# Eight stages on one core: statistics beside the stages' work, normalisation shared by VectorE and ScalarE, sums by groups

### Which function is being tuned?

```python
def _layernorm(x, axis=-1, eps=1e-05):
    m = jnp.mean(x, axis=axis, keepdims=True)
    v = jnp.var(x, axis=axis, keepdims=True)
    return (x - m) / jnp.sqrt(v + eps)

x = x + _layernorm(_L0_attn_ref(_layernorm(x, axis=-1), ...), axis=-1)
...
x = x + _layernorm(_L3_ffn_ref(_layernorm(x, axis=-1), ...), axis=-1)
```

```python
def _rmsnorm(x, w):
    return x * jax.lax.rsqrt(jnp.mean(x * x, axis=-1, keepdims=True) + EPS) * w
```

### What was edited?

Statistics of y: `dve_see` puts the `bn_stats` of a part of y into VectorE's program of the stage, behind a wait for `y_out`: titan four tiles at each of three steps, split and mla two tiles at the end of seven `dve_tall` steps, linear two tiles at five batches, moe1 all (four behind each gathered group), mamba four tiles at three steps, gqa all (four behind each clip), layer0 none. The rest is taken at the stage's end.

The sum: `add_up` takes the place of `sum_up`. `dve_scales` makes scale (the inverse root) and shift (-mean times it, one operation more). ScalarE normalises y's tiles 4 to 15, VectorE 0 to 3. VectorE adds y to x by groups of four tiles, each behind its rows, and takes the statistics of x right behind each addition. GpSimd adds nothing any more. There is no second `mark_end` in a stage, so GpSimd, TensorE, ScalarE and SP go on into the next stage when the one before has ended.

The input: `normalise_x` makes groups 0 and 2 on VectorE, 1 and 3 on ScalarE. In gqa the root mean square is worked out from the variance: the mean of the squares of a normalised row is var / (var + eps), where r[4] holds var + eps. Its rows go from x to y at once, eight on each engine; xn itself is made afterwards by ScalarE (`xn_kept`), and Square, the reduction and 16 rows are gone, as is GpSimd's wait for the rows.

The output is stored in four transfers of 256 KB, each behind its group's addition.

```diff
@@ build @@
-            dve_normalise(M, M.x, M.xn, S("xn_done"))
+            normalise_x(M, name == "gqa")
             stage(M)
             M.mark_end()
-            sum_up(M, i == 0)
-            M.mark_end()
-        M.wait_ended(M.sp)
-        nc.sync.dma_start(dst, M.x).then_inc(out_sem, 16)
-        nc.sync.wait_ge(out_sem, 16)
+            add_up(M)
+        for g in range(GROUPS):
+            nc.sync.wait_ge(S("x_sum").sem, S("x_sum").base + g + 1)
+            tiles = slice(4 * g, 4 * g + 4)
+            nc.sync.dma_start(dst[:, tiles, :], M.x[:, tiles, :]).then_inc(out_sem, 16)
+        nc.sync.wait_ge(out_sem, 16 * GROUPS)
@@ new functions @@
+def dve_see(M, first, n, signal, k):
...
+    dve.wait_ge(signal, k)
+    for t in range(first, first + n):
+        nc.vector.bn_stats(st[:, t, :], M.y[:, t, :]).then_inc(dve.link(), 1)
+    M.seen = first + n
+
+def dve_scales(M, src, at, seen, done):
+    mean, var, rstd, room = dve_moments(M, [src[:, t, :] for t in range(TILES)], TILES, at, seen=seen)
+    dve_rsqrt(M, var, rstd, room)
+    M.dve.settle()
+    _, r = stats_room(M, at, TILES)
+    M.nc.vector.scalar_tensor_tensor(r[:, 1, :], mean, -1.0, rstd, ALU.mult, ALU.mult).then_inc(done.up(), 1)
+
+def act_rows_of(M, out, src, scale, shift, tiles, done):
+    for t in tiles:
+        last = M.nc.scalar.activation(out[:, t, :], src[:, t, :], ACT.Identity, bias=shift[:, t:t + 1], scale=scale[:, t:t + 1])
...
+def add_up(M):
...
+    dve_scales(M, M.y, Y_ROOM, M.seen, S("y_scaled"))
+    act.wait_ge(S("y_scaled"), 0)
+    act_rows_of(M, M.y, M.y, scale, shift, range(4, TILES), S("yn_act"))
+    dve.wait_ge(S("y_scaled"), 0)
+    dve_rows_of(M, M.y, M.y, scale, shift, range(4), S("yn_dve"))
...
+    for g in range(GROUPS):
+        tiles = slice(4 * g, 4 * g + 4)
+        if g:
+            dve.wait_ge(S("yn_act"), 4 * g - 1)
...
+        nc.vector.tensor_tensor(M.x[:, tiles, :], M.x[:, tiles, :], M.y[:, tiles, :], ALU.add).then_inc(S("x_sum").up(), 1)
+        dve.wait_ge(S("x_sum"), g)
+        for t in range(4 * g, 4 * g + 4):
+            nc.vector.bn_stats(st[:, t, :], M.x[:, t, :]).then_inc(dve.link(), 1)
+    M.seen_x = TILES
+
+def normalise_x(M, root):
...
+    dve_scales(M, M.x, X_ROOM, M.seen_x, S("x_scaled"))
...
+    if root:
...
+        stt(square, r[:, 4, :], -EPS, r[:, 5, :], ALU.add, ALU.mult).then_inc(dve.link(), 1)
+        dve.settle()
+        tt(square, square, r[:, 5, :], ALU.mult).then_inc(dve.link(), 1)
+        dve.settle()
+        ts(square, square, EPS, None, ALU.add).then_inc(dve.link(), 1)
+        dve_rsqrt(M, square, inverse, room)
+        dve.settle()
+        tt(scale2, r[:, 5, :], inverse, ALU.mult).then_inc(dve.link(), 1)
+        tt(shift2, r[:, 1, :], inverse, ALU.mult).then_inc(S("x_rooted").up(), 1)
+        scale, shift, out, done = scale2, shift2, M.y, S("x_rooted")
...
+    for g in range(GROUPS):
+        tiles = range(4 * g, 4 * g + 4)
+        if g % 2:
+            act_rows_of(M, out, M.x, scale, shift, tiles, S("xn_act"))
+        else:
+            dve_rows_of(M, out, M.x, scale, shift, tiles, S("xn_dve"))
+    if root:
+        act_rows_of(M, M.xn, M.x, r[:, 5, :], r[:, 1, :], range(TILES), S("xn_kept"))
@@ stages, one each @@
+            g = s - 4
+            if 0 <= g < GROUPS:
+                dve_see(M, 4 * g, 4, S("y_out"), g)
...
+def dve_see_batch(A, s):
+    b = A.out_of(s)
+    if A.ends and b is not None:
+        dve_see(A.M, 2 * b, 2, A.M.sig("y_out"), b)
```

More of the change, by code:

```diff
@@ L420, in dve_rsqrt, with stats_room, dve_moments @@
         nc.vector.scalar_tensor_tensor(y, t, 1.5, y, ALU.add, ALU.mult).then_inc(done.up() if done and i == 2 else dve.link(), 1)
[L423 removed]
+def stats_room(M, at, n):
+    return (M.stats[:, at:at + 6 * n].rearrange("p (t s) -> p t s", s=6),
+            M.stats[:, at + 6 * n:at + 12 * n].rearrange("p (k t) -> p k t", k=6))
+def dve_moments(M, tiles, n, at, done=None, seen=0):
     nc, dve = M.nc, M.dve
     tt, ts, stt = nc.vector.tensor_tensor, nc.vector.tensor_scalar, nc.vector.scalar_tensor_tensor
[L427 to L430 removed]
+    st, r = stats_room(M, at, n)
+    for i in range(seen, n):
+        nc.vector.bn_stats(st[:, i, :], tiles[i]).then_inc(dve.link(), 1)
     dve.settle()
@@ L441, in dve_moments @@
     return r[:, 0, :], r[:, 4, :], r[:, 5, :], r[:, 3, :]
-def dve_normalise(M, src, out, done):
+Y_ROOM, X_ROOM = 192, 0
+def dve_see(M, first, n, signal, k):
     nc, dve = M.nc, M.dve
-    mean, var, rstd, room = dve_moments(M, [src[:, t, :] for t in range(TILES)], TILES, 0)
-    dve_rsqrt(M, var, rstd, room)
-    dve.settle()
-    for t in range(TILES):
-        nc.vector.tensor_scalar(out[:, t, :], src[:, t, :], mean[:, t:t + 1], rstd[:, t:t + 1], ALU.subtract,
-                                ALU.mult).then_inc(done.up(), 1)
@@ new lines, in act_rows_of, with dve_rows_of @@
+def act_rows_of(M, out, src, scale, shift, tiles, done):
+    for t in tiles:
+        last = M.nc.scalar.activation(out[:, t, :], src[:, t, :], ACT.Identity, bias=shift[:, t:t + 1], scale=scale[:, t:t + 1])
+        last.then_inc(done.up(), 1)
+def dve_rows_of(M, out, src, scale, shift, tiles, done):
+    for t in tiles:
+        last = M.nc.vector.tensor_scalar(out[:, t, :], src[:, t, :], scale[:, t:t + 1], shift[:, t:t + 1], ALU.mult, ALU.add)
+        last.then_inc(done.up(), 1)
+def add_up(M):
+    nc, dve, act, S = M.nc, M.dve, M.act, M.sig
+    _, r = stats_room(M, Y_ROOM, TILES)
+    scale, shift = r[:, 5, :], r[:, 1, :]
+    M.wait_ended(dve)
+    M.wait_ended(act)
+    dve_scales(M, M.y, Y_ROOM, M.seen, S("y_scaled"))
[3 more added lines that the diff above has]
+    dve_rows_of(M, M.y, M.y, scale, shift, range(4), S("yn_dve"))
+    M.wait_loaded(dve, "x")
+    st, _ = stats_room(M, X_ROOM, TILES)
+    for g in range(GROUPS):
[3 more added lines that the diff above has]
+        else:
+            dve.wait_ge(S("yn_dve"), 3)
+        nc.vector.tensor_tensor(M.x[:, tiles, :], M.x[:, tiles, :], M.y[:, tiles, :], ALU.add).then_inc(S("x_sum").up(), 1)
[3 more added lines that the diff above has]
+    M.seen_x = TILES
@@ new lines, in normalise_x @@
+def normalise_x(M, root):
+    nc, dve, act, S = M.nc, M.dve, M.act, M.sig
+    tt, ts, stt = nc.vector.tensor_tensor, nc.vector.tensor_scalar, nc.vector.scalar_tensor_tensor
+    _, r = stats_room(M, X_ROOM, TILES)
+    dve_scales(M, M.x, X_ROOM, M.seen_x, S("x_scaled"))
+    scale, shift, out, done = r[:, 5, :], r[:, 1, :], M.xn, S("x_scaled")
+    if root:
+        square, inverse = r[:, 2, :], r[:, 3, :]
+        room, scale2, shift2 = (M.stats[:, 400 + 32 * i:416 + 32 * i] for i in range(3))
+        stt(square, r[:, 4, :], -EPS, r[:, 5, :], ALU.add, ALU.mult).then_inc(dve.link(), 1)
[8 more added lines that the diff above has]
+        scale, shift, out, done = scale2, shift2, M.y, S("x_rooted")
+    dve.wait_ge(done, 0)
+    act.wait_ge(done, 0)
+    for g in range(GROUPS):
+        tiles = range(4 * g, 4 * g + 4)
+        if g % 2:
+            act_rows_of(M, out, M.x, scale, shift, tiles, S("xn_act"))
+        else:
+            dve_rows_of(M, out, M.x, scale, shift, tiles, S("xn_dve"))
+    if root:
+        act_rows_of(M, M.xn, M.x, r[:, 5, :], r[:, 1, :], range(TILES), S("xn_kept"))
@@ L459, in pe_turn, with wait_xn @@
+def wait_xn(M, engine, g):
+    engine.wait_ge(M.sig("xn_act" if g % 2 else "xn_dve"), 4 * (g // 2) + 3)
+def pe_turn(M, src, ready=None):
     pe = M.pe
     for g in range(GROUPS):
-        pe.wait_ge(normed, 4 * g + 3 + TILES * again)
+        if ready:
+            ready(g)
+        else:
+            wait_xn(M, pe, g)
         for k in range(4):
@@ L939, in even_of @@
         return (s - 4) // 4 if s >= 4 and (s - 4) % 4 == 3 else None
+    ends = True
     def out_of(self, s):
@@ L2152, in dve_program @@
                 dve.settle()
-                tt(M.y[:, tiles, :], M.y[:, tiles, :], back[:, k, tiles, :], ALU.add).then_inc(dve.link(), 1)
+                last = tt(M.y[:, tiles, :], M.y[:, tiles, :], back[:, k, tiles, :], ALU.add)
+                last.then_inc(S("y_out").up() if k else dve.link(), 1)
+            dve_see(M, 4 * g, 4, S("y_out"), g)
     def move(n):
```

67 lines of the change are left out of this document (28 added, 39 removed).

### What did one profiled run look like?

The page is one execution under the profiler, slowest core; times in us unless marked ns, Lnnn a source line. Parts: engine busy times, 40 slices in busy tenths (PEclk is TensorE's granted clock), DMA queues, the critical chain, the costliest instruction groups (busy, mean ns, idle before and its releaser), DMA issues.

```text
span 4152.0 us, 78108 instructions
## 1 busy us (share of the span) xinstructions
PE 3428.1 (83%) x29021; PEld 2242.4 (54%) x29021; DVE 2974.4 (72%) x8021; ACT 2186.5 (53%) x5233; POOL 1567.0 (38%) x1453
## 2 busy tenths in 40 slices
PE   6868856447758888675699999999999999999996
PEld 4534535413224555353366666666666666666665
DVE  6465575458875455897678888888888888888874
ACT  4224422236523321585366666666666666666663
POOL 0110012436740000000455555555555555555551
PEclk9989977769979989898799999999999999999997
DMA  1000004510000000000000001001001000100000
GB/s 51 1 5 1 1 11 121 155 41 0 0 5 1 2 1 1 28 1 28 11 17 18 17 14 47 14 18 44 14 20 41 18 17 14 47 14 18 17 14 17
DMA packets 34170, 94.04 MB, mean 23 GB/s; under 512 B 5009, under 2 KB 15121, under 8 KB 32001
## 3 DMA queue, kind: packets, MB, share of 16 engines
q1 hardware_dynamic: 31264, 83.87, 7.0%
q0 software_dynamic: 2528, 5.18, 0.7%
HBM read 52.40 MB, written 5.18 MB: 14 GB/s over the span
## 4 chain that ended last, share of the span: by engine, by line
issue 31%; PE 28%; DVE 25%; ACT 11%; POOL 2%; DMA 2%; POOLq 1%; SPq 0%; ACTq 0%; DVEq 0%
PE psum L401 4%; PE psum L3044 4%; PE psum L3013 4%; PE psum L396 4%; DVE scratch L3145 3%; ACT y L3104 3%; PE psum L3030 2%; PE psum L2986 2%; DVE scratch L3194 2%; DVE scratch L3147 2%; ACT L3104 1%; ACT L3077 1%; ACT xn L3099 1%; DVE scratch L3148 1%; PE psum L2938 1%
## 5 line engine op out<-in xcount | busy, mean ns | idle before, releaser
L3300 POOL TENSOR_TENSOR scratch<-scratch 128x512 f32<-128x512 f32 x384 | 488.8, 1273 | 279.8 <-DVE scratch L3148 279.8
L3293 POOL TENSOR_TENSOR xn<-y,scratch 128x384 f32<-128x384 f32 x384 | 317.4, 827 | 638.7 <-DVE scratch L3196 638.6
L3094 ACT ACTIVATE y<-psum 128x512 f32<-128x512 f32 x384 | 229.5, 598 | 613.9 <-DVE scratch L3148 613.9
L3044 PE MATMUL psum<-weights,scratch 128*128 128x512 f32 x768 | 420.5, 630 | 50.7 <-ACT y L3094 37.5
L401 PE MATMUL psum<-table,xn 128*128 128x128 f32 x1648 | 273.5, 292 | 216.1 <-DVE xn L451 215.2
L3349 POOL TENSOR_TENSOR x<-x,y 128x640 f32<-128x640 f32 x8 | 23.7, 2959 | 1122.9 <-DVE y L451 1122.9
L401 PE MATMUL psum<-table,scratch 128*128 128x128 f32 (+1 forms) x2260 | 368.2, 284 | 73.3 <-ACT scratch L3116 32.0
L3104 ACT ACTIVATE y<-psum,scratch 128x96 f32<-128x96 f32 x1536 | 401.8, 354 | 14.4 <-DVE scratch L3208 13.8
L3194 DVE TENSOR_REDUCE scratch<-y 128x4 f32<-128x384 f32 x384 | 211.0, 550 | 263.0 <-ACT y L3104 263.0
L2986 PEld LDWEIGHTS psum<-scratch 64*64 64x64 f32 x6144 | 266.2, 133 | 221.2 <-issue 221.2
L401 PEld LDWEIGHTS psum<-table,scratch 128*128 128x128 f32 (+1 forms) x2260 | 267.0, 146 | 133.5 <-issue 72.0
(11 more groups left out here) (524 smaller groups left out, 7733.9 us busy)
## 6 DMA issues: line engine op xcount, KB each, us to landing
scratch<-scratch SPq DMA_DIRECT2D x96, 256.0 KB, 3.1
scratch<-experts_dram SPq DMA_DIRECT2D x47, 384.0 KB, 4.0
weights<-layer_dram SPq DMA_DIRECT2D x6, 1357.0 KB, 9.4
weights<-layer_dram SPq DMA_DIRECT2D x6, 1356.5 KB, 6.7
scratch<-scratch SPq DMA_DIRECT2D x48, 128.0 KB, 3.0
weights<-gqa_dram SPq DMA_DIRECT2D x2, 1738.5 KB, 8.5
results_dram<-scratch SPq DMA_DIRECT2D x11, 256.0 KB, 4.2
weights<-mamba_dram SPq DMA_DIRECT2D x2, 665.5 KB, 4.4
```

Source lines behind the costliest of these rows:

```text
L3044: mm(RAW, window(m)[:, i * P:i * P + P], weight(m, "wqkv")[:, at:at + 512], start=True, stop=True).then_inc(S("rows_made").up(), 1)
L3293: gtt(probs[t % 2][:, :, P - KB:], E[t % 2], over_keys(small[t % 4][:, 1, :]), ALU.mult).then_inc(S("divided_pool").up(), 1)
L3300: gtt(out, out, sines, ALU.add).then_inc(S("rope_sum").up(), 1)
```

### How long did it take before?

| what | value |
|---|---|
| median of three runs | 4154.13 us (4153.99 to 4158.27) |
| profiled execution, its time | 4153.5 us |
| its span, first to last instruction | 4152.0 us |
| mean granted TensorE clock | 0.927 of full speed |
| busy: PE, DVE, ACT, POOL | 83%, 72%, 53%, 38% of the span |
| DMA | 94.04 MB moved, 23 GB/s on average |

### What happened to the run time?

New time over old: 0.9867, so faster.

| | before | after |
|---|---|---|
| median | 4154.06 us (four runs) | 4099.27 us (four runs, 4095.7 to 4102.35) |
| profiled execution, span | 4153.5, 4152.0 us | 4095.7, 4094.4 us |
| granted TensorE clock | 0.927 | 0.936 |

The ratio is 0.9867, with a 95% interval of 0.985 to 0.9885: 48 to 62 us less. Four times were a small sample: over ten executions of the changed kernel (those and six more from the experiments) the median is 4101.5, and before's stays between 4151 and 4154. The forecast of 4114 is then still 12 us above the time.

The account below looks back on a forecast made before the run. VectorE's chain at stage boundaries, for which TensorE's flips idle 215.2 us, was taken as the bound. Terms for start, stages, boundaries and end sum to 39.75 off 4153.5; with 0.6 for the median 4114 us, range 4102 to 4134.

Parts of the forecast that it names:

- boundaries: Between stages: y's rows, sum, an extra operation per normalisation and faster flips together gain 3.3 us each, bounds 2.6 and 3.8.
- gqa's root: Gqa's front: root mean square from the variance brings second moments to first flip from 15.47 to 7.97 us, gain 7.5.
- start and end: First stage loses 0.6 us as ScalarE's table load precedes its rows; the end gains 2.7, bounds 1 and 3.5.
- What begins earlier: Without the second barrier GpSimd's next-stage work stands beside y's scales: mla -1.4, gqa -0.4, linear -0.8 us.
- The statistics taken early: Y's statistics moved from stage ends into loops gain 9.85 us in sum, less what loops lose (mla -1.35).
- Y's rows: At a boundary VectorE does four of y's 16 rows, ScalarE twelve beside it: gain 3.06 us.
- the sum's pace: At a boundary, adding y to x and x's statistics take 6.2 us instead of 6.44, gain 0.2.
- its cover: Gqa: ScalarE's kept xn rows end 15.1 to 15.7 us after the second moments, before its first copy; bounds -0.5 and 0.
- Mla's memset: At mla's boundary GpSimd's memset of 2.34 us holds the scales' integer tensor_scalar on VectorE: -1.4 us, bounds -2.5 and 0.
- GpSimd beside linear: Linear's boundary: GpSimd's short weight-preparation operations stand beside the whole chain of rows and scales: -0.8 us, bounds -2.5 and 0.3.
- the rival that was slower: Split's and mla's loops: VectorE waits for ScalarE's copy of y, 6.39 us at each of 14 waits; 4203 us, chance 0.04.
- the one that nothing but gqa would count: Boundaries: something hidden sets the first flip, so only gqa's 7.5 us are left; 4147 us, the same, chance 0.07.

Follow-up runs that it names:

- old_root: Changed kernel with gqa's root mean square as before (Square on ScalarE, reduction and 16 rows on VectorE, GpSimd's wait): 4111.97 us.
- x_rows_dve: Changed kernel with the 16 rows of x (of y in gqa) on VectorE alone, y's rows still shared: 4106.71 us.
- two_barriers: Changed kernel with the second barrier put back between the sum and the next stage: 4114.91 us.
- linear_late: Changed kernel with one more wait, so GpSimd's preparation of linear's weights starts only when x's scales are there: 4117.91 us.
- sees_only: Kernel before with the early statistics of y (dve_see and its calls) alone, all else as before: 4142.29 us, 0.9968 of before.
- no_see: Changed kernel with dve_see returning at once, so y's statistics are all taken at each stage's end: 4119.06 us, 0.9908 of before.
- warm_dense: Changed kernel with TensorE turning the identity into an unused bank at each boundary, more of it than in kept_warm: 4092.23 us.
- kept_warm: Changed kernel with TensorE turning the identity into an unused bank at each boundary, 59 flips in all, released by the sum's steps: 4104.97 us.
- after_again: Changed kernel unaltered, run again for a second profile: 4102.25 us.
- after_fourth: Changed kernel unaltered, run again for a fourth profile: 4099.82 us.
- after_third: Changed kernel unaltered, run again for a third profile: 4104.66 us.
- best: Changed kernel plus warm_dense, extra flips in layer0's front and titan, layer0's y statistics by groups, no last x statistics, gqa's and mla's memsets held back: 4078.65 us.

### Why was the prediction short?

Most of the sum held: boundaries, gqa's root, start and end are within 1 us of their terms. Three steps failed, all on the side of too little. "What begins earlier" charged linear 0.8 us, where 0.7 were gained; "The statistics taken early" charged mla 1.35 us, where nothing was paid; and the sum left TensorE's clock as it was, put at nothing without a reason, where split gained 3.1 us and linear 1.5 that go with the clock. That is 7.5 of the 12.5 us; the rest lies in stages whose executions differ by as much (titan 2.3, mamba 1.5, layer0 1.2), and the profiled executions differ by 2 us more than the medians do.

**Boundaries: right.** Y's rows 2.95 for 3.06; moments to first flip 15.57 for 15.7; the sum's pace; 28 us lost without ScalarE's share of y's rows, where 24 were forecast.

**Gqa: right, its cover just too short.** From x's moments (1181.87) to the first flip are 7.87 us, for 7.97. ScalarE's kept rows end 15.95 behind the moments, where 15.1 to 15.7 were forecast, and its first own copy comes 7.98 behind the first flip, 0.7 later than in the earlier trace rows; I had put at most 0.5 there, and took 0. *old_root* gives 7.2 for the whole, 0.3 less than the term:

```profile
1181.87 0.19 DVE L440 TENSOR_TENSOR stats<-stats 128x16 f32<-128x16 f32 x1
...
1188.47 2.14 DVE L485 TENSOR_SCALAR y<-x,stats 128x128 f32<-128x128 f32 x8
...
1189.74 3.65 PE L403 MATMUL psum<-table,y 128*128 128x128 f32 x16 [20.84 <-DVE y L485]
...
1191.57 6.25 ACT L479 ACTIVATE xn<-x,stats 128x128 f32<-128x128 f32 x16
...
1197.72 0.24 ACT L2736 COPY scratch<-psum 128x128 f32<-128x128 f32 x1
```

**Mla's memset: right in size, another instruction.** The prediction had the integer tensor_scalar of the scales held, as in the earlier trace rows, at 1.4 us. Here two float tensor_scalar, not the integer one, wait for the memset's end (1616.51), 1.55 us in all:

```profile
1614.17 2.34 POOL L2953 MEMSET scratch<- 128x2688 f32 x1 [394.18 <-DVEq L358]
...
1614.76 1.77 DVE L445 TENSOR_SCALAR stats<-stats 128x16 f32<-128x16 f32 x1
...
1614.84 1.71 DVE L446 TENSOR_SCALAR stats<-stats 128x16 f32<-128x16 f32 x1
...
1616.59 0.17 DVE L448 SCALAR_TENSOR_TENSOR stats<-stats 128x16 f32<-128x16 f32 x1
```

The Trainium skill ("SBUF — State Buffer", Who interferes with whom) counts tensor_scalar, but for the form that also writes out its accumulator, among the instructions that can contend with GpSimd when their operands meet further conditions. The two rows of 1.77 and 1.71 us agree with it; my reading of the earlier trace rows, the integer form alone, was too narrow.

**Start and end.** -1.0 for -0.6: ScalarE's rows begin 0.01 us behind the table load, so no drain was paid, but its group 1 comes a whole 0.69 us late:

```profile
21.75 1.28 ACT L479 ACT_TABLE_LOAD   x1 [21.75 <-DVE stats L474]
...
22.97 1.09 PE L403 MATMUL psum<-table,xn 128*128 128x128 f32 x4 [22.97 <-DVE xn L485]
...
23.04 3.19 ACT L479 ACTIVATE xn<-x,stats 128x128 f32<-128x128 f32 x8
...
24.74 2.82 PE L403 MATMUL psum<-table,xn 128*128 128x128 f32 x12 [0.69 <-ACT xn L479]
```

The end gained 3.6 for 2.7: what is left behind the last addition (4092.05) is 2.35 us, where 3.1 were taken.

```profile
4085.79 4.72 ACT L479 ACTIVATE y<-y,stats 128x128 f32<-128x128 f32 x12 [6.95 <-DVE stats L474]
...
4087.58 4.87 SPq L3497 DMA_DIRECT2D out_dram<-x  x4
...
4091.37 0.68 DVE L509 TENSOR_TENSOR x<-x,y 128x512 f32<-128x512 f32 x1
```

**GpSimd beside linear: wrong sign, and a question not asked.** The 0.8 stood for rows and scales beside GpSimd's short operations. Measured, linear's boundary is 0.4 longer than the plain ones (11.20 on average, against 10.79); but its last flip ends 9.8 us behind x's moments on average instead of 11.17, 1.4 gained where the flips and the operation more came to 0.3. Together that is +0.7. GpSimd's work had stretched sixteen rows on the path, and half of them left VectorE; *x_rows_dve*, with all sixteen there, loses it again. The step asked what GpSimd's work disturbs. It did not ask who waits for that work, nor what GpSimd's addition had done beside adding: the pause of 7.4 us came to linear with the change, and only the early start kept it off the path; without that start linear lost 10 and 13 us in *two_barriers* and *linear_late*. That the two met was luck, since the prediction had neither.

**TensorE's clock: not in the sum.** Every row of before was taken at the clock that it had there. In linear the four us from 9.5 us behind x's moments on, before and after:

```profile
568.70:572.70 4.00, 3.87 (x14) 2.20 (x13) 2.28 (x6) 1.87 (x2) 2.89 (x10) 0.56 0.00 0
```

```profile
552.76:556.76 4.00, 4.00 (x25) 2.79 (x24) 3.01 (x6) 3.60 (x6) 2.61 (x9) 1.00 0.00 0
```

The clock in these four us is 0.56, 0.55 and 0.55 in the three profiles before, and 1.00, 0.63, 1.00 and 1.00 in the four after; the one at 0.63 is the one whose linear takes 56.0 us instead of 54.7 to 54.9. In split, followed along ScalarE's instructions, 1.0 us is gained between 15 and 36 us behind x's moments, where the clock record has 6.8 us at the lower level before and 3.4 after, and some 2 by 121 us, where it has 3.4 before and none after. *sees_only* is as the changed kernel at both places; *no_see* has the first stretch as before, and only the second gain. So in all of these profiles the time goes with the clock. What moves the clock there stays open: a front that is done sooner leaves TensorE idle for less time, but in mamba, whose front is sooner too, the six us behind the last flip are at 0.58, 0.65 and 0.60 before, and at 1.00, 0.60, 0.96 and 0.53 after.

What the low clock costs can be estimated from titan: in *old_root* TensorE is at work at the lower level for 22.4 us there, in the changed kernel's first profile for 11.3, and titan takes 4.3 us more, 0.4 us for each. At that rate the 22 us fewer in all stages would come to 9. That the clock explains split's and linear's surplus is argued from these pairs, not shown: no run changed the clock in these two alone.

**Loops.** Mla's statistics cost nothing that shows (forecast 1.35): in the two profiles of before and after whose clock is alike there, ScalarE's fifth copy of y comes 211.2 us behind x's moments in both. Linear's cost 1.9 (1.7), titan's tail 0.55 to 0.8 (0.8). One early statistic waits for y, in mla's tail, and holds nothing up, since VectorE's next operation waits for TensorE:

```profile
1891.29 0.49 DVE L464 BATCH_NORM_STATS2 stats<-y 128x6 f32<-128x128 f32 x2 [6.64 <-ACT y L1231]
...
1893.25 0.26 DVE L1266 RECIPROCAL scratch<-psum 128x16 f32<-128x16 f32 x1 [1.47 <-PE psum L403]
```

So the rival that was slower had no part in it, nor had the one that nothing but gqa would count.

**The range** had its bounds from terms alone. Executions of one kernel differ by 13 to 20 us here (4142.5 to 4162.9 before), of which the three times at hand showed 4.3; and for gains that I had at nothing it went 12 us below the forecast, where the median came out 15 below.

### What carries over to other kernels?

When a barrier goes, list what starts earlier, and for each piece ask both who is disturbed by it and who waits for it. When work is taken off an engine, look for what its instructions carried beside the work: here, with GpSimd's addition gone, a pause of 7 us stood in the front of the next stage. An engine's rows that another engine stretched are worth more than their usual price when they leave. Where TensorE's clock differs between two kernels, part of a stage's difference can go with it; short spells of useless flips held the level in *warm_dense*, not in *kept_warm*, where TensorE paused 2.24 us among them. Before a fraction of a per cent is explained stage by stage, profile the same kernel more than twice: what one pair shows, as in mamba, the next may not.

### What did the hardware show that I had not expected?

Titan, with the same program on the same chip, took 248.3 us (*after_again*) and 252.6 (*old_root*), as TensorE's clock held or fell at 110 us; moe1 took 215.8 and 221.0 in two executions of one kernel on one chip (*after_fourth*, *after_third*). GpSimd paused 7.2 to 8.0 us ahead of one tensor_tensor whenever its addition in the boundaries was gone. Three of the four kernels with useless work for TensorE had medians 9 to 23 us lower, and *best*, with the highest mean clock (0.953), had the smallest spread: 1.6 us in four runs, where the others of four runs had 2 to 18.
